# Two output planes for four in a mixture-of-experts kernel, with tokens of an expert pair merged on TensorE

## The chip, the cores and the metric

The kernel runs on one core of a Trainium2 chip. The metric is the device time of one execution in microseconds (us). Before the change the median of three runs is 544.85 us (544.37 to 545.66). In the profile the engines are PE (TensorE), DVE (VectorE), ACT (ScalarE), POOL (GpSimd) and SP (SyncE, which here only issues transfers).

## The reference

The input x has 8 x 512 tokens of 128 numbers. The layer is x + 0.5 FFN(norm(x)), then x + attention(norm(x)), then x + 0.5 FFN(norm(x)) again with the same weights. The attention is a causal linear one with 16 heads. The FFN is a mixture of 64 experts of width 88 and a shared expert of width 176; every token goes to its six best experts, and an expert takes only the first 64 tokens that come to it:

```python
_, idx = jax.lax.top_k(scores + gate_b, K)
...
xb = jnp.zeros((E, CAP, D), xf.dtype).at[se, pos].set(xf[tok], mode='drop')
h = jax.nn.silu(jnp.einsum('ecd,eid->eci', xb, w1)) * jnp.einsum('ecd,eid->eci', xb, w3)
yb = jnp.einsum('eci,edi->ecd', h, w2)
...
y = jnp.zeros_like(xf).at[tok].add(contrib * wf[:, None])
z = jax.nn.silu(xf @ ws1.T) * (xf @ ws3.T) @ ws2.T
return (y + z).reshape(shape)
```

## The kernel before

Every engine has its own list of instructions, written out by hand; they meet only in semaphores. The order within an engine is the order of the code, so an instruction that waits holds all that stand behind it on its engine.

One FFN stage (`ffn(f)`, f = 0 and 1) goes as follows. `norm` updates x (below), normalises it into A, and SP writes A to the table rows_d in DRAM, later the softmax scores beside it. `top` finds the six best experts of each token on DVE and makes the mask M (L988) of chosen experts. Then four quarters of the experts are looked up one after another: `scan` (DVE) and `differences` (PE) count the tokens of each expert, `table` (DVE) and `look_up` (PE, L718) find which token stands in which of an expert's 64 slots, and `slots` (DVE) writes the token numbers tok_i and the places put_i. In before all four quarters come ahead of the expert loop. ACT may copy the differences (DR) only when all rows have reached DRAM, since DR lies where A lay.

The expert loop has 32 steps; a step s is a pair of experts, with 64 slots each in partitions 0 to 63 and 64 to 127. It is a pipeline over the engines:

- POOL gathers the 128 rows of a pair from rows_d (L445), up to 15 pairs ahead of the put that it issues next.
- PE turns the rows (`xb_turn`, L736), multiplies them by w1 and w3 (`hidden` of the pair before, L745), and multiplies by w2 (`expert_out` of the pair before that, L754). ACT copies the turned rows (L547) and takes the silu (L553), DVE multiplies (`gate`, L1055) and weighs each half of the output with its score (`weigh`, L1076, two instructions).
- POOL adds the 128 weighed rows to DRAM (`add`, L431, an accumulating scatter, called a put below). One put may not meet the same address twice, and it waits for the put before the last. So there are four planes of the output in DRAM: two for the halves of a pair, two for even and odd steps. The planes are zeroed by SP from a tile of zeros.

In between, the shared expert is computed in eight groups of 512 tokens. A group has two pieces of hidden layer (L684: two products of 512 columns each; silu on ACT, L541; gate on DVE, L1064) and one of output (L697; `shared_add`, L1069, adds it to x). `shared_part(s)` says which piece stands in which step. The hidden pieces of the first two groups are computed ahead of the look-up and kept in PL; their output pieces stand in steps 3 and 5. The other six groups take steps 6 to 29: hidden, hidden, output, and a step without a shared piece. I call such a run of four steps a period.

After the loop SP reads the planes back in four groups of token tiles, and `norm`'s `update` adds the four planes to x on DVE (L924), group after group, before the statistics of the next norm, or before x is written out at the end.

SP's queue, in order: the input, twelve small weights, the four writes of rows_d, the four writes of scores, the zeroing of the planes. The expert weights (8.4 MB) are issued from ACT's queue during the first norm (`loads`, L493), at 15.98 us.

## Time and profile before

| | us |
|---|---|
| median of three runs | 544.85 |
| the profiled execution | 544.47 |
| its span | 542.4 |
| PE busy | 364.4 (67%) |
| DVE busy | 311.9 (58%) |
| POOL busy | 235.8 (43%) |
| ACT busy | 208.1 (38%) |
| first look-up of the first FFN, first expert loop to its last put | 57.5, 61 to 169 |
| attention | 209 to 344 |
| second expert loop, first gather to last put | 404 to 509 |
| reading of the planes and update at the end | 511 to 539 |

The profiled execution took 2.1 us more than its span, the time from the first to the last instruction. The stages have different limits, so the shares of the whole span say little; what counts is what each stage waits for. A row of the timeline gives the start, the duration, the engine, the line of the kernel and the operation; an "xN" is that many instructions merged into one row. A 32-bit matrix product appears as two matmul instructions. What an engine waited for stands in brackets at the row's end, with the idle time ahead of it.

### The profile page before, as it was taken

The page shows a single profiled execution, that of the slowest core. Times are in us where ns is not written, and L with a number is a line of the kernel's source. Part 1 is how long each engine was busy: PE and PEld are TensorE (multiplying, and loading weights), DVE is VectorE, ACT ScalarE, POOL GpSimd, SP SyncE. Part 2 cuts the span into 40 slices and gives each one's busy share as a digit, 9 for nine tenths or more (in the row PEclk, how much of TensorE's full clock was granted, in tenths as well). Part 3 has the DMA queues.
Part 4 walks back from the last instruction along what each step waited for, and adds up shares of the span by engine and source line. Part 5 has one row for each costly group of instructions (what it writes and reads, how often), then busy time and mean ns, then how long its engine had stood idle before and what let it go on. Part 6 is the DMA issues. An engine that isn't in the chain of part 4 may idle for free.

```text
span 542.4 us, 14686 instructions
## 1 busy us (share of the span) xinstructions
PE 364.4 (67%) x5808; PEld 269.3 (50%) x5812; DVE 311.9 (58%) x999; ACT 208.1 (38%) x543; POOL 235.8 (43%) x215
## 2 busy tenths in 40 slices
PE   0875489999970013498999999318737999999100
PEld 0851277666650012266787888218316856676000
DVE  6379544445450796342777776294986445445177
ACT  4963111222230037755666663159712122223000
POOL 7151475788874000303333333001517878886500
PEclk9996556999995555676999999756855589999655
DMA  6897992000112998000111111364300100010297
GB/s 209 336 268 173 326 359 60 8 8 8 8 7 91 426 384 337 2 2 2 39 39 39 39 39 39 91 238 123 73 1 15 18 7 6 8 7 7 75 426 274
DMA packets 48585, 62.64 MB, mean 115 GB/s; under 512 B 21572, under 2 KB 36119, under 8 KB 46030
## 3 DMA queue, kind: packets, MB, share of 16 engines
q1 hardware_dynamic: 35875, 51.86, 27.4%
q10 hardware_dynamic: 387, 8.65, 5.1%
q0 software_dynamic: 12288, 1.70, 3.1%
q8 instruction: 17, 0.28, 0.2%
q14 instruction: 18, 0.15, 0.1%
HBM read 39.53 MB, written 31.46 MB: 131 GB/s over the span
## 4 chain that ended last, share of the span: by engine, by line
PE 52%; DVE 20%; DMA 14%; ACT 7%; issue 3%; POOL 1%; SPq 1%; POOLq 0%; ACTq 0%; DVEq 0%
PE bank L697 7%; DMA rows_d<-A 7%; PE bank L745 6%; PE upper L831 5%; PE bank L684 5%; DVE X L924 5%; PE upper L684 4%; DMA Cb<-planes_d 4%; DVE Cb L1064 3%; PE upper L754 3%; ACT A L487 3%; ACT Cb L541 3%; DVE bn L929 3%; PE bank L788 2%; PE bank L847 2%
## 5 line engine op out<-in xcount | busy, mean ns | idle before, releaser
L431 POOL DMA_INDIRECT planes_d<-Bb,put_i x64 | 100.8, 1575 | 28.6 <-issue 13.1
L459 POOL TENSOR_TENSOR Bb<-Cb,chm 128x576 f32<-128x576 f32 x32 | 36.9, 1183 | 125.6 <-DVE Cb L1116 65.9
L445 POOL DMA_INDIRECT A<-rows_d,tok_i x64 | 67.4, 1054 | 48.4 <-DVE put_i L1035 29.8
L651 PE MATMUL bank<-ident,A 128*128 128x128 f32 x96 | 22.6, 413 | 84.1 <-ACT A L487 67.4
L651 PEld LDWEIGHTS bank<-ident,A 128*128 128x128 f32 x96 | 18.1, 220 | 87.1 <-ACT A L487 54.7
L1076 DVE TENSOR_SCALAR Bb<-upper,A 64x128 f32<-64x128 f32 x128 | 44.4, 347 | 1.3
L1064 DVE TENSOR_TENSOR Cb<-Cb,upper 88x512 f32<-88x512 f32 x24 | 16.4, 683 | 44.8 <-ACT Cb L541 44.8
L412 POOL TENSOR_TENSOR Bb<-Eb,st 128x512 f32<-128x512 f32 x8 | 8.3, 1042 | 67.8 <-DVE st L974 67.8
L745 PEld LDWEIGHTS bank<-ring,w1s 128*88 128x88 f32 x256 | 32.1, 182 | 8.7 <-issue 7.6
L684 PE MATMUL bank<-XT,ws1s 128*88 128x512 f32 x56 | 32.9, 672 | 3.8 <-DVE Cb L1064 3.8
L541 ACT ACTIVATE Cb<-bank 88x512 f32<-88x512 f32 x24 | 14.2, 592 | 55.2 <-PE upper L684 55.2
L745 PE MATMUL bank<-ring,w3s 128*88 128x64 f32 x256 | 34.3, 263 | 0.0
L745 PE MATMUL bank<-ring,w1s 128*88 128x64 f32 x256 | 33.0, 258 | 0.3 <-ACT ring L547 0.3
L754 PE MATMUL upper<-w2s,ring 88*64 88x128 f32 x256 | 30.7, 321 | 0.6 <-DVE ring L1055 0.6
L684 PE MATMUL upper<-XT,ws3s 128*88 128x512 f32 x56 | 30.7, 631 | 0.0
L831 PE MATMUL upper<-A,Bb 32*32 32x128 f32 x1024 | 30.2, 271 | 0.6 <-issue 0.6
L594 ACT ACTIVATE A<-Bb,hm 128x512 f32<-128x512 f32 x32 | 20.5, 711 | 23.5 <-PE upper L831 21.5
L745 PEld LDWEIGHTS bank<-ring,w3s 128*88 128x88 f32 x256 | 28.9, 178 | 0.0
L487 ACT ACTIVATE A<-X,st 128x128 f32<-128x128 f32 x72 | 28.6, 482 | 0.0
L924 DVE TENSOR_TENSOR X<-X,A 128x1024 f32<-128x1024 f32 x8 | 9.8, 1225 | 32.3 <-DMA A<-planes_d 32.1
L1055 DVE TENSOR_TENSOR ring<-ring,bank 88x128 f32<-88x128 f32 x64 | 18.0, 281 | 17.1 <-ACT ring L553 17.0
L697 PE MATMUL bank<-ws2s,Cb 88*128 88x128 f32 x192 | 24.6, 281 | 3.8 <-DVE Cb L1064 3.8
(162 smaller groups left out, 824.9 us busy)
## 6 DMA issues: line engine op xcount, KB each, us to landing
planes_d<-zeros SPq DMA_DIRECT2D x8, 2048.0 KB, 19.3
rows_d<-A SPq DMA_DIRECT2D x8, 512.0 KB, 4.1
A<-planes_d SPq DMA_DIRECT2D x4, 1024.0 KB, 5.8
PL<-planes_d SPq DMA_DIRECT2D x4, 1024.0 KB, 9.9
Bb<-planes_d SPq DMA_DIRECT2D x4, 1024.0 KB, 13.7
Cb<-planes_d SPq DMA_DIRECT2D x4, 1024.0 KB, 18.0
w1s<-in_w1T ACTq DMA_DIRECT2D x1, 2816.0 KB
w3s<-in_w3T ACTq DMA_DIRECT2D x1, 2816.0 KB
```

The source lines that it names most:

```text
L431: pool.indirect_dma_start(out=planes_d[f], in_=Y[:, s, :], in_offset=None, out_offset=bass.IndirectOffsetOnAxis(ap=put_i[:, s:s + 1], axis=0),
L445: pool.indirect_dma_start(out=GAT[:, t % RING, :], out_offset=None, in_=rows_d, in_offset=bass.IndirectOffsetOnAxis(ap=tok_i[:, t:t + 1], ...
L459: pool.tensor_tensor(out=VX[:, :, :, c, :].rearrange("p q h f -> p (q h) f"), in0=VN.rearrange("p q h f -> p (q h) f"), in1=chm[:, c:c + 1 ...
L487: ins = act.activation(A[:, i, :], X[:, i, :], ACT.Identity, bias=st[:, 1, i:i + 1], scale=st[:, 4, i:i + 1])
L651: ins = pe.transpose(bank[g % 2][:, (i % 4) * P:(i % 4 + 1) * P], A[:, i, :], ident[:, :])
L684: ins = pe.matmul(bank[bk][0:I, :], w[:, k * I:(k + 1) * I], XT[:, 512 * g:512 * g + 512], start=True, stop=True)
L697: ins = pe.matmul(bank[SHARED[0]][:, i * D:(i + 1) * D], hs(g)[k][:, i * P:(i + 1) * P], ws2s[:, k, :], start=(k == 0), stop=(k == 1))
L745: ins = pe.matmul(bank[2 + s % 2][0:I, cols], w[:, 2 * s + k, :], XBT[s % 2][:, CAP * k:CAP * k + CAP], start=True, stop=True)
L754: ins = pe.matmul(bank[(4, 7)[s % 2]][CAP * k:CAP * k + CAP, 0:D], GT[s % 2][:, CAP * k:CAP * k + CAP], w2s[:, 2 * s + k, :], start=True, ...
L831: ins = pe.matmul(bank[4 + g][CHUNK * c:CHUNK * c + CHUNK, q * P:(q + 1) * P] .rearrange("p (j t) -> p j t", j=4), KT[rows, t0:t0 + CHUNK] ...
L924: then(dve.tensor_tensor(xt, xt, PLANES[g].rearrange("p (i k d) -> p i k d", i=GI, k=4)[:, :, k, :], ALU.add))
L1076: ins = dve.tensor_scalar(Y[rows, s, :], bank[(4, 7)[s % 2]][rows, 0:D], GAT[rows, s % RING, col:col + 1], 0.5, ALU.mult, ALU.mult)
```

## The change

**Planes.** After expert_out the second half of a pair is compared with the first. `spread` (DVE) makes a diagonal of the first half's token numbers, `token_rows` (PE, a product with ones) copies them into partitions 64 to 127, and `match` (DVE, four operations) makes the 64 x 64 matrices SAME of equal tokens and moves put_i of a matched row out of bounds, so that the scatter leaves it out. In the loop `merge` (PE) multiplies SAME with the weighed second half, and `add_second` (DVE) adds the result to the first half. Each planes tensor has 2T rows instead of 4T, 4 MB instead of 8. The factor 0.5 moves from `weigh` to `update`, which has two fused multiply-adds for four additions. A step's rows reach the put one turn later, and the loop has 35 turns instead of 34.

**Order.** The first two quarters are looked up ahead of the loop; the products of the other two stand in its turns 0 to 2. POOL gathers at most 11 pairs ahead instead of 15. The hidden pieces that are computed early are now those of groups 6 and 7, and their output pieces stand in turns 32 and 33; groups 0 to 5 take turns 8 to 31.

**Transfers.** SP zeroes the first planes directly behind the small weights, ahead of the rows; the expert weights are issued from SP in quarters, the first behind the rows, the others behind the scores, and each quarter has its own semaphore.

**DVE ahead of the look-up.** The mask is made by comparing one tensor with a constant, not two tensors with each other. Four casts of constants stand behind the first norm instead of behind `top`.

The core of the difference:

```diff
+    AHEAD = 11
+    SPREAD, ROW_TURN, MATCH = (4, 10, 18), (5, 11, 19), (6, 11, 19)
...
-        PLANES = (A_flat, PL[:, :], Bb[:, 0:T], Cb[:, 0:T])
+        HP = T // 2
+        PLANES = (A_flat[:, 0:HP], A_flat[:, HP:T], PL[:, 0:HP], PL[:, HP:T])
...
-            if s in (3, 5):
-                return (s - 3) // 2, 2
-            g, k = divmod(s - 6, 4)
-            return (EARLY + g, k) if 0 <= g < NSH - EARLY and k < 3 else None
+            if NS <= s < NS + EARLY:
+                return NSH - EARLY + s - NS, 2
+            g, k = divmod(s - 8, 4)
+            return (g, k) if 0 <= g < NSH - EARLY and k < 3 else None
...
+            def load_experts(h):
+                ex = slice(HE * h, HE * h + HE)
+                for dst, src in ((w1s, w1T), (w3s, w3T), (w2s, w2T)):
+                    sp.dma_start(dst[:, ex, :], src[:, ex, :]).then_inc(w_in[h], 16)
+
+            sp.wait_ge(zero_set, 1)
+            clear_planes(sp, 0)
...
+                if f == 0:
+                    load_experts(0)
...
-                    ahead = min(NS, s + RING)
+                    ahead = min(NS, s + AHEAD)
...
+                            pe.wait_ge(same_ready, NQT * f + (2, 3, 3, 4, 4, 4)[g])
...
+                def token_rows(h):
+                    pe.wait_ge(rows_set, NQT * f + h + 1)
+                    if NQT * f + h:
+                        pe.wait_ge(same_ready, NQT * f + h)
+                    ss = slice(QSL * h, QSL * h + QSL)
+                    pe.matmul(bank[LOOK[1]][CAP:P, :], ones[:, :], ROWS[:, ss, :].rearrange("p s c -> p (s c)"),
+                              start=True, stop=True).then_inc(rows_ps, 1)
+
+                def merge(s):
+                    if s % QSL == 0:
+                        pe.wait_ge(same_ready, NQT * f + s // QSL + 1)
+                    pe.wait_ge(weighed, f * NS + s + 1)
+                    pe.matmul(bank[(4, 7)[s % 2]][0:CAP, D:2 * D], SAME[:, s, :], Y[CAP:P, s, :], start=True, stop=True)\
+                        .then_inc(merged, 1)
...
-                for s in range(NS + 2):
+                for s in range(NS + 3):
                     if s < NS:
                         xb_turn(s)
+                    if s >= 3:
+                        merge(s - 3)
                     if 1 <= s <= NS:
                         hidden(s - 1)
...
-                    for k in range(4):
-                        then(dve.tensor_tensor(xt, xt, PLANES[g].rearrange("p (i k d) -> p i k d", i=GI, k=4)[:, :, k, :], ALU.add))
+                    for k in range(2):
+                        then(dve.scalar_tensor_tensor(xt, PLANES[g].rearrange("p (i k d) -> p i k d", i=GI, k=2)[:, :, k, :], 0.5,
+                                                      xt, ALU.mult, ALU.add))
...
-                    return dve.tensor_tensor(M[:, :, tiles], RP[:, tiles, 0:NE].rearrange("p i e -> p e i"),
-                                             BI[:, tiles, 0:NE].rearrange("p i e -> p e i"), ALU.not_equal)
+                    return dve.tensor_scalar(M[:, :, tiles], RP[:, tiles, 0:NE].rearrange("p i e -> p e i"), -2.5e30, None,
+                                             ALU.is_le)
...
+                def match(h):
+
+                    ss = slice(QSL * h, QSL * h + QSL)
+                    dve.wait_ge(rows_ps, NQT * f + h + 1)
+                    then(dve.tensor_tensor(SAME[:, ss, :], bank[LOOK[1]][CAP:P, :].rearrange("p (s c) -> p s c", s=QSL),
+                                           sl[CAP:P, 1, ss].unsqueeze(2).broadcast_to([CAP, QSL, CAP]), ALU.is_equal))
+                    then(dve.tensor_reduce(sl[CAP:P, 0, ss], SAME[:, ss, :], AX, ALU.max))
+                    then(dve.scalar_tensor_tensor(sl[CAP:P, 0, ss], sl[CAP:P, 0, ss], float(T), sl[CAP:P, 1, ss], ALU.mult, ALU.add))
+                    dve.scalar_tensor_tensor(put_i[CAP:P, ss], sl[CAP:P, 0, ss], 2.0, plane0[CAP:P, ss], ALU.mult, ALU.add)\
+                        .then_inc(same_ready, 1)
...
+                def add_second(s):
+                    dve.wait_ge(merged, f * NS + s + 1)
+                    dve.tensor_tensor(Y[0:CAP, s, :], bank[(4, 7)[s % 2]][0:CAP, D:2 * D], Y[0:CAP, s, :], ALU.add).then_inc(y_sb, 1)
...
-                for s in range(NS + 2):
+                for s in range(NS + 3):
                     if 1 <= s <= NS:
                         gate(s - 1)
-                    if s >= 2:
+                    if s == 1:
+                        match(0)
+                    if s >= 3:
+                        add_second(s - 3)
+                    if 2 <= s < NS + 2:
                         weigh(s - 2)
```

On PE the loop begins like this before, in the order of the instruction list. L704 to L718 are differences and look_up of the last quarter, L736 the turning of a pair's rows, L745 hidden, L754 expert_out, L697 a shared output piece:

```order
L704 MATMUL upper<-Eb,before_b 128x16
L708 MATMUL upper<-Eb,step_b 128x512
L709 MATMUL upper<-Eb,next_b 128x512
L718 MATMUL upper<-A,Bb 64x33 x16
L736 MATMUL bank<-ident,A 128x128
L736 MATMUL upper<-ident,A 128x128
L745 MATMUL bank<-ring,w1s 88x64 x2
L745 MATMUL bank<-ring,w3s 88x64 x2
L736 MATMUL bank<-ident,A 128x128
```

And now, from the third quarter on, whose first product is L738 (L742 and L743 are its others, L754 its look_up, L793 token_rows, L773 the turning, L784 hidden):

```order
L773 MATMUL bank<-ident,A 128x128
L738 MATMUL upper<-Eb,before_b 128x16
L742 MATMUL bank<-Eb,step_b 128x512
L743 MATMUL bank<-Eb,next_b 128x512
L754 MATMUL bank<-A,Bb 64x33 x16
L793 MATMUL upper<-Eb,ones 64x512
L773 MATMUL upper<-ident,A 128x128
L784 MATMUL bank<-ring,w1s 88x64 x2
L784 MATMUL bank<-ring,w3s 88x64 x2
L738 MATMUL upper<-Eb,before_b 128x16
```

The products of the last two quarters and token_rows now stand between the first turns.

On DVE the same place reads so before; L1055 is gate, L1076 weigh, L1061 the gates of an early shared group, L1031 to L1035 slots of the last quarter:

```order
L1031 TENSOR_SCALAR top<-upper,c_of_p 128x256
L1032 TENSOR_REDUCE sl<-top 128x8
L1033 TENSOR_TENSOR sl<-sl,upper 128x8
L1034 CAST tok_i<-sl 128x8
L1035 SCALAR_TENSOR_TENSOR put_i<-sl,plane 128x8
L1055 TENSOR_TENSOR ring<-ring,bank 88x128 x2
L1076 TENSOR_SCALAR Bb<-upper,A 64x128 x2
L1061 TENSOR_TENSOR PL<-PL 88x512 x2
```

And now, from the first gate (L1136) on: match (L1114 to L1118), slots of the third quarter (L1098 to L1102), the second gate:

```order
L1136 TENSOR_TENSOR ring<-ring,bank 88x128
L1114 TENSOR_TENSOR Eb<-upper,sl 64x512
L1116 TENSOR_REDUCE sl<-Eb 64x8
L1117 SCALAR_TENSOR_TENSOR sl<-sl 64x8
L1118 SCALAR_TENSOR_TENSOR put_i<-sl,plane 64x8
L1098 TENSOR_SCALAR top<-bank,c_of_p 128x256
L1099 TENSOR_REDUCE sl<-top 128x8
L1100 TENSOR_TENSOR sl<-sl,bank 128x8
L1101 CAST tok_i<-sl 128x8
L1102 SCALAR_TENSOR_TENSOR put_i<-sl,plane 64x8
L1136 TENSOR_TENSOR ring<-ring,bank 88x128
```

Nine operations stand between the first gate and the second. In the middle of the loop, where a step has no shared piece, PE's list is now the following; L800 is merge, L808 expert_out, L718 and the lines after it a hidden piece of the next group:

```order
L731 MATMUL bank<-ws2s,Cb 128x128 x8
L773 MATMUL upper<-ident,A 128x128
L800 MATMUL upper<-Bb,Eb 64x128
L784 MATMUL bank<-ring,w1s 88x64 x2
L784 MATMUL bank<-ring,w3s 88x64 x2
L808 MATMUL upper<-w2s,ring 64x128 x2
L773 MATMUL bank<-ident,A 128x128
L800 MATMUL upper<-Bb,Eb 64x128
L784 MATMUL bank<-ring,w1s 88x64 x2
L784 MATMUL bank<-ring,w3s 88x64 x2
L808 MATMUL upper<-w2s,ring 64x128 x2
L718 MATMUL bank<-XT,ws1s 88x512
```

Before, the same rows stood there without the two of the merge.

## Rows read from the trace of the kernel before

**Rows 1.** windows of the second loop and the attention: us; busy us of each engine; clock; DMA

```profile
209.00:344.00 135.00, 117.10 (x4229) 92.14 (x4229) 78.69 (x173) 82.53 (x138) 36.85 (x32) 0.88 0.15 44
...
414.00:433.00 19.00, 18.98 (x106) 16.66 (x105) 8.70 (x23) 2.96 (x11) 15.04 (x14) 0.50 0.08 12
433.00:499.00 66.00, 62.25 (x439) 41.61 (x439) 31.61 (x86) 17.66 (x57) 53.02 (x39) 0.97 0.09 8
```

**Rows 2.** timeline, POOL, second loop: start us, us, engine, line, operation [idle before <-releaser]

```profile
403.92 1.08 POOL L445 DMA_INDIRECT A<-rows_d,tok_i  x1 [12.37 <-DVE put_i L1035]
...
439.45 1.05 POOL L445 DMA_INDIRECT A<-rows_d,tok_i  x1 [0.30 <-issue]
440.81 1.59 POOL L431 DMA_INDIRECT planes_d<-Bb,put_i  x1 [0.31 <-issue]
...
508.60 1.55 POOL L431 DMA_INDIRECT planes_d<-Bb,put_i  x1 [0.30 <-issue]
```

**Rows 3.** timeline, PE, ACT and DVE, one period of four steps, second loop

```profile
449.04 1.09 PE L684 MATMUL bank<-XT,ws1s 128*88 128x512 f32 x2 [0.32 <-DVE Cb L1064]
...
451.65 0.68 DVE L1064 TENSOR_TENSOR Cb<-Cb,upper 88x512 f32<-88x512 f32 x1 [1.84 <-ACT Cb L541]
...
452.39 2.05 PE L697 MATMUL bank<-ws2s,Cb 88*128 88x128 f32 x16 [0.32 <-DVE Cb L1064]
...
455.45 0.33 PE L736 MATMUL bank<-ident,A 128*128 128x128 f32 x1
...
455.62 0.46 PE L745 MATMUL bank<-ring,w1s 128*88 128x64 f32 x4
...
456.42 0.27 ACT L553 ACTIVATE ring<-bank 88x128 f32<-88x128 f32 x1 [0.33 <-PE bank L745]
...
456.69 1.09 PE L684 MATMUL bank<-XT,ws1s 128*88 128x512 f32 x2
...
456.93 0.71 DVE L1076 TENSOR_SCALAR Bb<-upper,A 64x128 f32<-64x128 f32 x2
...
460.04 1.09 PE L684 MATMUL bank<-XT,ws1s 128*88 128x512 f32 x2 [0.32 <-DVE Cb L1064]
```

**Rows 4.** timeline, end of the kernel

```profile
511.37 0.81 SPq L324 DMA_DIRECT2D A<-planes_d  x2
...
518.62 5.00 DVE L924 TENSOR_TENSOR X<-X,A 128x1024 f32<-128x1024 f32 x4 [13.86 <-DMA A<-planes_d]
...
534.23 5.00 DVE L924 TENSOR_TENSOR X<-X,Cb 128x1024 f32<-128x1024 f32 x4 [0.24 <-DMA Cb<-planes_d]
```

**Rows 5.** timeline, DVE: last cast of the first stage, last mask of the second

```profile
49.96 0.42 DVE L1010 CAST seg<-Bb 128x512 bf16<-128x512 f32 x1
...
396.00 1.10 DVE L988 TENSOR_TENSOR Bb<-Cb 128x512 bf16<-128x512 f32 x1
```

**Rows 6.** timeline, PE: the first look-up of either stage

```profile
57.51 1.16 PE L718 MATMUL bank<-A,Bb 128*64 128x33 bf16 x16 [4.57 <-ACT A L534]
...
400.33 1.15 PE L718 MATMUL bank<-A,Bb 128*64 128x33 bf16 x16 [0.78 <-DVE Bb L1023]
```

**Rows 7.** timeline, POOL, first loop, the first put

```profile
85.66 1.63 POOL L431 DMA_INDIRECT planes_d<-Bb,put_i  x1 [4.41 <-DMA planes_d<-zeros]
```

**Rows 8.** timeline, PE, two look-ups of the second stage

```profile
404.91 1.15 PE L718 MATMUL upper<-A,Bb 128*64 128x33 bf16 x16 [2.43 <-DVE Bb L1023]
...
408.38 1.15 PE L718 MATMUL bank<-A,Bb 128*64 128x33 bf16 x16 [1.33 <-DVE Bb L1023]
```

**Rows 9.** timeline, a step of the second loop at half clock

```profile
415.00 0.42 PE L736 MATMUL bank<-ident,A 128*128 128x128 f32 x1
...
416.59 0.27 ACT L553 ACTIVATE ring<-bank 88x128 f32<-88x128 f32 x1 [0.86 <-PE bank L745]
...
417.11 0.48 PE L736 MATMUL upper<-ident,A 128*128 128x128 f32 x1
```

**Rows 10.** timeline, PE, the first wide shared product of the second loop

```profile
432.92 2.01 PE L684 MATMUL bank<-XT,ws1s 128*88 128x512 f32 x2
```

138 lines of the change are left out of this document (91 added, 47 removed).

## The prediction

> **What bounds the kernel now.** I read the busy tenths and the granted clock of the page first, then the table of stages, then the chain of waits, and then the timeline of one expert loop, engine by engine. The reader is to see two things. In the expert loops TensorE (PE) is busy almost without a break: 18.98 of 19 us at half clock, then 62.25 of 66 us at a mean granted clock of 0.97 [rows 1]. GpSimd (POOL) is no less full: it issues its first gather at 403.92 and its last put starts at 508.60 [rows 2]. One gather costs 1.05 + 0.30 us, one put 1.59 + 0.31 us while both alternate, so 3.25 us for a step, and 1.86 us (1.55 + 0.31) once the gathers are used up. PE runs through four steps in 460.04 - 449.04 = 11.0 us, 2.75 us each [rows 3]. So POOL falls behind during the first half and is hardly idle: what PE alone gains in a loop is not gained. Behind each loop stands the reading of the planes, with sixteen additions on VectorE (DVE). At the end of the kernel these are fully exposed: reads issued at 511.37, first addition at 518.62, last group begun at 534.23 and 5.00 us long [rows 4].
>
> **The smaller planes.** A group has two additions instead of four. Four take 5.00 us [rows 4], so two take 2.5. The fused multiply-add has the same element count and two inputs; I give it the same time. In the middle update DVE is the engine that is waited for, since it also makes the statistics: four groups give 4 x 2.5 = 10.0 us. The first group arrives 518.62 - 511.37 = 7.25 us after the issue for 2 MB; the fourth, for 8 MB, at 534.23, so 2 MB cost (534.23 - 518.62) / 3 = 5.2 us. With half the bytes the first group comes 2.6 us earlier. Middle: -12.6. At the end the last group then starts about 4.65 + 3 x 2.6 = 12.5 us after the issue instead of 22.9, and is 2.5 us shorter: -12.9, of which I take -12.5, because the output writes still run beside the reads. Bounds for the two together: -20 (the update becomes bound by transfers) to -27.
>
> **The front of both FFN stages.** The mask line L988 takes 1.10 us with two strided inputs; a contiguous cast of the same size, one input, took 0.42 [rows 5]. Its replacement has one input and the same strides: between 0.42 and 1.10. I take 0.6, that is 0.5 less for each of four, all on DVE's path: -2.0 a stage, bounds 0 and -2.8.
> By the Trainium skill (VectorE: DVE Perf Modes, The perf-mode tier table) a one-source fp32 operation in SBUF runs at twice the rate of one with two tensors; that would give the full -2.8 a stage. No row here shows it for strided fp32 input.
> In the first stage the look-up began at 57.51, in the second at 400.33 [rows 6]. The rest of that stage stands 342.8 us earlier too, but in the first stage scan and look-up are pushed apart by the wait for rows_d: with the distance of the second stage (400.33 less the end of the masks at 397.1: 3.2) it would have started at 53.7. That wait of 3.8 us goes when weights no longer compete with the rows, and so do the four casts ahead of the scans (1.0 us, the last of them in [rows 5]), which now lie in a gap of DVE. The zeroing is half as large and comes first, so the 4.41 us for which the first put waited [rows 7] go; they are worth 3.3 at the loop's end, not more, because POOL had slack of 1 us there. What is late next is the scores: issued at once, with half the bytes ahead of them, they are not.
>
> **The expert loop, second stage.** This is where the change costs.
> (a) Two quarters of the look-up leave the path ahead of the loop; a quarter took 408.38 - 404.91 = 3.47 us [rows 8]. PE enters the loop at about 407.0 (first gather issued at 403.92, some 2.5 us to landing on the page), not at 412.9. POOL gains nothing: its first gather hangs on the first quarter, which doesn't move.
> (b) Every step now has a loop over engines in it. merge(s-3) stands ahead of hidden(s-1) in PE's order and waits for the weighing which DVE did in the step before, behind gate and add_second. In a step without shared piece: hidden starts at 455.62, silu at 456.42 (+0.80), weighing at 456.93 (+0.51) with 0.71 to its end; add_second before it adds 0.2, the semaphore 0.06, the merge 0.19 (as one of the two out-products). 0.80 + 0.51 + 0.20 + 0.71 + 0.06 + 0.19 = 2.47 us, where such a step takes 456.69 - 455.45 = 1.24 now [rows 3]. At half clock the silu starts 1.59 us behind the turn, 1.4 behind hidden, so the step is 1.4 + 0.51 + 0.2 + 0.71 + 0.06 + 0.3 = 3.2 us instead of 417.11 - 415.00 = 2.11 [rows 9]. In a step with a shared piece PE has 1.8 us of wide products over the chain, and the next wide product waits for the shared gate anyway (456.69 to 460.04, 3.35 us, with 0.32 idle [rows 3]): there the merge is hidden.
> (c) Start: eight steps of 3.2 = 25.3; the moved products (two quarters of about 2.2: 1.15 and the differences ahead, [rows 8]) 4.4; one token_rows product at half clock 1.7 (half of a pair like that at 432.92, [rows 10]); and 1.5 for DVE, which has match(0), slots(2), table(3) and slots(3) between its gates. 407.0 + 32.9 = 439.9 for the first wide shared product; it was 432.92 [rows 10]: +7.0.
> (d) Then five full periods up to the last shared output: each gains one step of 1.24 -> 2.47 and some hundredths more where the output piece is followed by a merge: +1.41, so 7.1. At steps 12 and 20 PE waits for match, four DVE operations behind the weighing (0.68 as L1064, [rows 3], the reduction as much, two small ones: 1.85 us), 0.65 each: 1.3. The other two token_rows lie in the stall.
> (e) End: two output pieces of 2.05 us [rows 3] now lie in steps 32 and 33, each with shared_add ahead of add_second on DVE, instead of plain steps: +3.1.
> Sum on PE and DVE: 7.0 + 8.4 + 3.1 = 18.5. Before, POOL's last put started 3.8 us behind its data; now it follows them at once: -3.7. The loop ends 14.8 us later, less 2.0 for the masks: **+12.8**.
> POOL's own floor: put 0 at about 421, 21 x 3.25 + 10 x 1.86 = 86.9 us to the last, so 507.8 against 508.60. It isn't the bound any more.
> Cost of (b) to (e), from below: if the merge wait were covered everywhere, POOL's floor, -1; from above: 3 us more for DVE's queue in the start and 0.3 more per step of semaphore time, about +21.
>
> **First stage.** 14.8 - 2.0 - 3.8 - 1.0 - 3.3 = **+4.7**.
>
> **Sum.** Profiled execution 544.47 (span 542.4 and 2.1 around it; 0.4 below the median of 544.85). 544.5 + 4.7 - 12.6 + 12.8 - 12.5 = 536.9. I say 537.
>
> **Rivals.**
> A. *The merge chain is covered and POOL is the bound.* For it: POOL's 3.25 us a step is above the 3.1 that I get for PE. Then both loops end at POOL's floor: second -0.9, first about -9, updates -25: 510. Against it: the order of the two engines, which puts the merge ahead of the next hidden product. Half-covered cases lie between 515 and 530. Chance 0.20.
> B. *The clock.* The wide shared products carried PE from half to full clock: through 414 to 433 PE was busy 18.98 of 19 us with narrow products and had 0.50; the level rose only after 432.92 [rows 1, 10]. They now come later and with 1.2 us idle once in four steps. At half clock a period of four is about 3 x 5.9 + 3.2 = 20.9 us against 12.4: 8.5 us for each period lost. One lost in each loop gives 554; the whole gain of 7.6 is used up from the first one on. Against it: in the attention stage PE was busy 117.10 of 135 us and had a mean clock of 0.88 [rows 1]. Chance 0.13.
> The Trainium skill (TensorE: Matmul & The Clock Gate, Part 1: The HAM clock gate) says that the gate passes half or all of the pulses by how busy the array has lately been, so more idle time speaks for B; by that rule alone, with PE at 88% in the new period, no time can be given, and the trace agrees in so far as the level fell in every longer pause.
> C. *The first stage's front does not move* (4 MB of zeros now stand ahead of the rows on the same queue and hold them as long as the weights did): +3.8, 541. Zeros of 8 MB and 1 MB of scores took from 57 to 85.66 [rows 7], so 4 MB take some 13 us and are done 30 us before the rows are needed. Chance 0.05.
> D. *DVE's queue costs more than I gave it* (spread, match and the shared gates delay gate and weighing in most steps, not in four): 0.5 us a step over 64 steps is +30 at most, and 8 us of it cancel the gain: slower, about 550. Against it: DVE's work in a period is 4 x (0.28 + 0.20 + 0.71) + 2.1 = 6.9 of 12.4 us. Chance 0.07.
> Forecast, 530 to 544: 0.55.
>
> **How the numbers follow.** This kernel can be told from no change by about 0.2%, 1.1 us. Slower: nearly all of B and D, 0.19. Same: the edges between these cases and the forecast, 0.04. Faster: 0.77. Range: from 523 (half of A) to 549 (half of B and D).
>
> **What would show it.** Right: PE's idle time ahead of the merge line is about 1.2 us once in four steps, put down to DVE's weighing, and a period of 12.4 us; the first wide shared product about 33 us behind the loop's start; put 31 within 0.5 us of add_second(31); two additions a group and about 4.7 us from the read's issue to the first of them. Wrong: a period near 11, POOL without gaps (A), a granted clock of 0.5 in the middle of a loop (B), a look-up at 57 us (C), or waits of DVE's own operations ahead of the gates (D).

## The result, and the profile after

The changed kernel is slower. Its median is 567.3 us over 10 runs (562.23 to 571.14), that of the kernel before beside it 543.92 us over 10 runs (539.61 to 545.66); the ratio is 1.0433, with a 95% interval of 1.0395 to 1.0471. The prediction was 537 us, faster. The profiled execution took 567.38 us and has a span of 565.6, against 542.4.

I cut both spans at GpSimd's first gather and last put of each loop, since these four marks exist in every kernel of this case:

| us | before | after | change | predicted |
|---|---|---|---|---|
| start to first gather | 61.1 | 54.3 | -6.8 | -6.8 |
| first loop | 108.0 | 142.7 | +34.8 | +11.5 |
| last put to first gather of the second stage | 234.8 | 215.1 | -19.8 | -14.6 |
| second loop | 104.7 | 131.6 | +27.0 | +14.8 |
| last put to the end | 33.8 | 21.9 | -11.9 | -12.5 |
| span | 542.4 | 565.6 | +23.2 | -7.6 |

Outside the loops the first stretch came as predicted, the last within 0.6 us, and the middle 5.2 us better. The two loops cost 61.7 us, not 26.3: the whole miss of 31 us is there, with 35.4 in the loops and 4.6 back outside. That the first stretch agrees to 0.1 us is in part luck: the experiments below with the same front have their first gather between 52.05 and 54.74.

The table of stages, for the loop's start, its middle and its end, then the tail of the first loop and the attention (columns as in [rows 1]):

```profile
412.00:450.80 38.80, 30.28 (x171) 19.09 (x172) 21.42 (x63) 5.77 (x19) 25.01 (x21) 0.54 0.07 10
450.80:498.00 47.20, 45.84 (x282) 26.52 (x280) 26.63 (x76) 10.52 (x33) 36.68 (x28) 0.97 0.08 9
498.00:545.00 47.00, 41.35 (x268) 26.85 (x267) 19.91 (x58) 8.18 (x26) 24.21 (x17) 0.89 0.05 4
183.00:199.00 16.00, 11.96 (x54) 9.67 (x54) 4.49 (x14) 1.56 (x2) 6.21 (x4) 0.53 0.02 2
204.00:344.00 140.00, 108.20 (x3800) 84.83 (x3802) 91.88 (x238) 90.51 (x157) 36.89 (x32) 0.84 0.23 76
```

In [rows 1] TensorE had no idle time in the narrow part and a mean clock of 0.97 from 433 to 499. Now it is idle 8.5 of the first 38.8 us, nearly full in the middle, and then idle 5.65 of 47 us with the clock at 0.89. The loop's end in the first stage runs at 0.53.

Where [rows 3] show a period of the second loop at full clock, the trace of the changed kernel has this, for TensorE, VectorE and ScalarE. L773 turns the rows, L800 is the merge, L784 hidden, L808 expert_out, L1159 weigh, L1165 add_second:

```profile
476.25 0.33 PE L773 MATMUL bank<-ident,A 128*128 128x128 f32 x1
476.30 0.28 DVE L1136 TENSOR_TENSOR ring<-ring,bank 88x128 f32<-88x128 f32 x1 [0.85 <-ACT ring L584]
476.50 0.28 DVE L1165 TENSOR_TENSOR Bb<-upper,Bb 64x128 f32<-64x128 f32 x1
476.70 0.71 DVE L1159 TENSOR_SCALAR Bb<-upper,A 64x128 f32<-64x128 f32 x2
477.46 0.43 PE L800 MATMUL upper<-Bb,Eb 64*64 64x128 f32 x2 [0.88 <-DVE Bb L1159]
477.82 0.53 PE L784 MATMUL bank<-ring,w1s 128*88 128x64 f32 x4
...
478.59 0.44 PE L808 MATMUL upper<-w2s,ring 88*64 88x128 f32 x4
478.70 0.27 ACT L584 ACTIVATE ring<-bank 88x128 f32<-88x128 f32 x1 [1.80 <-PE bank L784]
478.96 1.09 PE L718 MATMUL bank<-XT,ws1s 128*88 128x512 f32 x2
...
480.75 0.27 PE L773 MATMUL upper<-ident,A 128*128 128x128 f32 x1
480.95 0.43 PE L800 MATMUL upper<-Bb,Eb 64*64 64x128 f32 x2
481.31 0.53 PE L784 MATMUL bank<-ring,w1s 128*88 128x64 f32 x4
...
482.44 1.09 PE L718 MATMUL bank<-XT,ws1s 128*88 128x512 f32 x2
```

The loop over engines is there, as predicted: the merge waits 0.88 us for the weighing (L1159), and the plain step takes 478.96 - 476.25 = 2.71 us (2.47 predicted, 1.24 before). But the second merge, which waits for nothing, isn't free either: 0.36 us pass from its start to hidden's, and it begins 0.20 behind the turn where hidden began 0.10 behind it. That is 0.46 us a step, not 0.19.

The wait doesn't come behind all of the six plain steps of a loop. Behind turns 11 and 19 token_rows (L793, 1.07 us) fills it. It is 0.88 us behind turns 15, 23 and 27 (merges at 125.82, 152.68 and 169.10 in the first loop, 477.46, 504.32 and 520.72 in the second), and 1.14 us behind turn 31 (183.96 and 535.59).

GpSimd in the second loop, the counterpart of [rows 2]: first gather, first put, then the loop's end.

```profile
412.08 1.09 POOL L478 DMA_INDIRECT A<-rows_d,tok_i  x1 [11.35 <-DVE put_i L1102]
432.64 1.63 POOL L464 DMA_INDIRECT planes_d<-Bb,put_i  x1 [5.49 <-issue]
...
513.75 1.57 POOL L464 DMA_INDIRECT planes_d<-Bb,put_i  x1 [3.61 <-DVE Bb L1165]
...
543.71 1.55 POOL L464 DMA_INDIRECT planes_d<-Bb,put_i  x1 [1.03 <-DVE Bb L1165]
```

GpSimd has idle time before puts of the loop's end and is released there by add_second (L1165). It isn't the bound, so rival A is out.

TensorE at the start of the two loops, for [rows 6, 8 and 10]. The first two rows are of the first stage, the others of the second:

```profile
63.35 0.48 PE L773 MATMUL bank<-ident,A 128*128 128x128 f32 x1 [6.95 <-DMA A<-rows_d,tok_i]
...
75.73 1.15 PE L754 MATMUL upper<-A,Bb 128*64 128x33 bf16 x16 [3.56 <-DVE Bb L1090]
...
414.51 0.45 PE L773 MATMUL bank<-ident,A 128*128 128x128 f32 x1 [0.29 <-DMA A<-rows_d,tok_i]
...
427.43 1.15 PE L754 MATMUL upper<-A,Bb 128*64 128x33 bf16 x16 [3.62 <-DVE Bb L1090]
...
444.60 0.69 PE L800 MATMUL upper<-Bb,Eb 64*64 64x128 f32 x2 [0.48 <-DVE Bb L1159]
...
448.16 0.68 PE L800 MATMUL upper<-Bb,Eb 64*64 64x128 f32 x2 [0.47 <-DVE Bb L1159]
...
450.76 2.01 PE L718 MATMUL bank<-XT,ws1s 128*88 128x512 f32 x2
```

Two things show. The first gather of the first stage, issued at 54.28, releases TensorE at 63.35, 9.07 us later; in the second stage it takes 414.51 - 412.08 = 2.43. And a step at half clock takes 448.16 - 444.60 = 3.56 us (3.2 predicted). The last look_up waits 3.6 us for table (L1090), which stands in VectorE's queue behind match, slots and the gates.

The clock, in the second loop and at the end of the first: TensorE around one wait of each.

```profile
503.12 0.33 PE L773 MATMUL bank<-ident,A 128*128 128x128 f32 x1
504.32 0.43 PE L800 MATMUL upper<-Bb,Eb 64*64 64x128 f32 x2 [0.88 <-DVE Bb L1159]
504.68 0.85 PE L784 MATMUL bank<-ring,w1s 128*88 128x64 f32 x4
505.32 0.79 PE L784 MATMUL bank<-ring,w3s 128*88 128x64 f32 x4
```
```profile
183.96 0.68 PE L800 MATMUL upper<-Bb,Eb 64*64 64x128 f32 x2 [1.14 <-DVE Bb L1159]
184.58 0.85 PE L784 MATMUL bank<-ring,w1s 128*88 128x64 f32 x4
```

Behind the wait of 0.88 us at 504.3 the same product takes 0.85 us where it took 0.53 at full clock: the level fell from 2.4 to 1.2 GHz. The same wait at 477.46 did not bring it down, nor did the 1.14 us at 535.59. In both loops the level outlasts the first of the three waits of 0.88 us and falls behind the second and the third. In the second loop the output pieces (L731) start at 459.07, 472.66, 485.93, 499.52, 515.92 and 530.78: periods of 13.6, 13.3, 13.6, 16.4 and 14.9 us. The first loop has the same five periods. Each time the level came back with the next wide product or two, so a fall costs 3.1 or 1.6 us of a period. Behind 183.96 no hidden pieces follow, the level stays low, and from the sixth output piece to the last put the first loop needs 17.8 us (179.16 to 197.00), the second 12.9 (530.78 to 543.71). So rival B took place, late in each loop.

The end, where [rows 4] show four additions a group:

```profile
551.72 2.48 DVE L992 SCALAR_TENSOR_TENSOR X<-A,X 128x1024 f32<-128x1024 f32 x2 [8.77 <-DMA A<-planes_d]
...
559.96 2.48 DVE L992 SCALAR_TENSOR_TENSOR X<-PL,X 128x1024 f32<-128x1024 f32 x2 [0.43 <-DMA PL<-planes_d]
```

Two fused additions take 2.48 us as taken (2.5), the first group comes 5.26 us behind the read issued at 546.46 (4.65 predicted), and the last one 13.5 (12.5). The masks (for [rows 5]) read so:

```profile
404.65 0.62 DVE L1063 TENSOR_SCALAR Bb<-Cb 128x512 bf16<-128x512 f32 x1
```

Now 0.62 us against 1.10, where I took 0.6: a factor of 1.8. The Trainium skill (VectorE: DVE Perf Modes, The perf-mode tier table) has a one-source fp32 operation at twice the rate of one with two tensors. By that, as an estimate, the mask would take 0.55 us; measured, with this strided input, it takes 0.62. The full 2.8 us a stage of the prediction were more than a factor of two gives (four times 0.55, 2.2): they used the 0.42 of the contiguous cast.

The gain in the middle that I had not predicted is 5.2 us, and it lies in the attention: from its first product with wqkv to the first addition of its result to x it takes 126.50 us, against 131.83. Half as many bytes of zeros are written beside it. But e2 (below) writes no more zeros than the changed kernel and is slow there all the same. The stretch in the changed kernel, in the kernel before and in e2:

```profile
235.59:362.09 126.50, 110.43 (x4220) 87.52 (x4220) 76.36 (x161) 73.63 (x121) 36.89 (x32) 0.92 0.14 34
```
```profile
220.07:351.90 131.83, 114.72 (x4220) 90.58 (x4220) 76.12 (x161) 73.73 (x121) 36.85 (x32) 0.89 0.13 32
```
```profile
206.10:336.91 130.81, 113.98 (x4220) 90.36 (x4220) 76.25 (x160) 73.65 (x121) 36.86 (x32) 0.89 0.13 32
```

The work is the same, the DMA share within 0.01; what differs is the granted clock. The eleven kernels of this case with 4 MB of zeros take 125.3 to 130.8 us here, the three with 8 MB (before, e3, e7) 130.4 to 133.4. So the zeros are not shown to be the cause, and a few us of any comparison below can be the attention's.

### The profile page after: what moved, and what is told of

Read it like the earlier page. It is cut to its first block, busy times and chain, and to the rows that moved or that the text cites. A ratio compares the mean times of both kernels' runs of the same rounds, so it can differ in the third digit from the quotient of the medians.

```text
span 565.6 us, 15083 instructions
## 1 busy us (share of the span) xinstructions
PE 417.5 (74%) x5952; PEld 284.8 (50%) x5956; DVE 320.6 (57%) x1087; ACT 208.9 (37%) x543; POOL 239.6 (42%) x216
## 4 chain that ended last, share of the span: by engine, by line
PE 61%; DVE 23%; DMA 7%; ACT 5%; issue 3%; SPq 1%; POOLq 0%; DVEq 0%; ACTq 0%
PE bank L784 9%; PE bank L731 6%; PE bank L718 5%; PE upper L899 5%; PE upper L800 4%; PE upper L718 4%; PE upper L808 3%; ACT A L520 3%; DVE Bb L1159 2%; DVE Cb L1061 2%; DVE bn L998 2%; PE bank L684 2%; PE bank L691 2%; PE bank L856 2%; PE bank L915 2%
## 5 line engine op out<-in xcount | busy, mean ns | idle before, releaser
L464 POOL DMA_INDIRECT planes_d<-Bb,put_i x64 | 103.4, 1616 | 86.7 <-DVE Bb L1165 49.8
L1136 DVE TENSOR_TENSOR ring<-ring,bank 88x128 f32<-88x128 f32 x64 | 18.2, 285 | 65.3 <-ACT ring L584 65.1
L1159 DVE TENSOR_SCALAR Bb<-upper,A 64x128 f32<-64x128 f32 x128 | 44.2, 345 | 1.3 <-PE upper L808 0.4
L584 ACT ACTIVATE ring<-bank 88x128 f32<-88x128 f32 x64 | 17.5, 273 | 70.8 <-PE bank L784 70.6
L1147 DVE TENSOR_TENSOR Cb<-Cb,upper 88x512 f32<-88x512 f32 x24 | 16.4, 683 | 45.9 <-ACT Cb L572 45.9
L800 PE MATMUL upper<-Bb,Eb 64*64 64x128 f32 x128 | 31.8, 334 | 11.6 <-DVE Bb L1159 11.6
L784 PE MATMUL bank<-ring,w1s 128*88 128x64 f32 x256 | 39.3, 286 | 0.0
L718 PE MATMUL bank<-XT,ws1s 128*88 128x512 f32 x56 | 36.6, 740 | 0.9 <-DVE put_i L1118 0.9
L784 PEld LDWEIGHTS bank<-ring,w1s 128*88 128x88 f32 x256 | 30.6, 187 | 13.1 <-issue 11.7
L784 PE MATMUL bank<-ring,w3s 128*88 128x64 f32 x256 | 36.0, 272 | 0.0
L718 PE MATMUL upper<-XT,ws3s 128*88 128x512 f32 x56 | 33.4, 682 | 0.0
L808 PE MATMUL upper<-w2s,ring 88*64 88x128 f32 x256 | 32.7, 340 | 0.0
L784 PEld LDWEIGHTS bank<-ring,w3s 128*88 128x88 f32 x256 | 30.5, 187 | 0.0
L800 PEld LDWEIGHTS upper<-Bb,Eb 64*64 64x64 f32 x128 | 13.7, 150 | 32.3 <-issue 16.0
```

Source lines behind the costliest of these rows:

```text
L464: pool.indirect_dma_start(out=planes_d[f], in_=Y[:, s, :], in_offset=None, out_offset=bass.IndirectOffsetOnAxis(ap=put_i[:, s:s + 1], axis=0),
L718: ins = pe.matmul(bank[bk][0:I, :], w[:, k * I:(k + 1) * I], XT[:, 512 * g:512 * g + 512], start=True, stop=True)
L784: ins = pe.matmul(bank[2 + s % 2][0:I, cols], w[:, 2 * s + k, :], XBT[s % 2][:, CAP * k:CAP * k + CAP], start=True, stop=True)
L800: pe.matmul(bank[(4, 7)[s % 2]][0:CAP, D:2 * D], SAME[:, s, :], Y[CAP:P, s, :], start=True, stop=True)\
L808: ins = pe.matmul(bank[(4, 7)[s % 2]][CAP * k:CAP * k + CAP, 0:D], GT[s % 2][:, CAP * k:CAP * k + CAP], w2s[:, 2 * s + k, :], start=True, ...
L1159: ins = dve.tensor_scalar(Y[rows, s, :], bank[(4, 7)[s % 2]][rows, 0:D], GAT[rows, s % RING, col:col + 1], None, ALU.mult)
```

## The experiments

The theories. **1**: the merge's place ahead of hidden makes a loop over the engines, and that carries most of the loops' cost. **B**: part of the cost is clock, lost in the waits of that loop. **3**: the first gathers of the first loop share the DMA engines with 6.3 MB of weights (nine transfers of 704 KB; the expectations say 6.2). **4**: VectorE's queue delays the start. **5**: the shared pieces come later than they need to. Against them: the merge and the comparison cost what they cost wherever they stand (their own time on TensorE and VectorE), or VectorE's order is what matters.

**e1, both orders swapped.** On TensorE `merge(s - 3)` moves behind `expert_out(s - 2)`, on VectorE `add_second(s - 3)` behind `weigh(s - 2)`:

```diff
-                    if s >= 3:
-                        merge(s - 3)
                     if 1 <= s <= NS:
                         hidden(s - 1)
...
                         expert_out(s - 2)
+                    if s >= 3:
+                        merge(s - 3)
...
-                    if s >= 3:
-                        add_second(s - 3)
                     if 2 <= s < NS + 2:
                         weigh(s - 2)
+                    if s >= 3:
+                        add_second(s - 3)
```

> The changed kernel, but on PE merge(s-3) stands behind expert_out(s-2), and on DVE add_second(s-3) behind weigh(s-2). Theory 1, the loop over the engines: hidden(s-1) no longer waits behind the merge for DVE's weighing, so the 0.88 us of idle PE in a turn without a shared piece and the idle at half clock in the first eight turns go, and with them the drops of the clock that they cause: 567 falls to about 550. Rival, the products themselves (0.46 us of PE in each of 64 turns, 29 us in all, and the moved look-ups): the order hardly matters, 562 or more.

Measured: 532.64 us, ratio to the kernel before 0.9792 (0.9734 to 0.985). The span is 529.4 us, 36 below the changed kernel's. The direction is theory 1's, and it is twice the gain that I had written down.

**e2, no merge.** The merge and add_second are left out, so the matched second halves are missing in the output; the comparison stays. GpSimd's put now waits for the weighing, and at the first step of a quarter for match.

```diff
-                    if s >= 3:
-                        merge(s - 3)
...
-                    if s >= 3:
-                        add_second(s - 3)
```

> The changed kernel without merge and add_second (the second halves' matched rows are dropped, so that part of the sum is left out); spread, token_rows and match stay. Theory 1 expects the whole price of the merge path: 64 x 0.46 us of PE and the waits behind it, about 567 - 30 - 8 = 530, with a period of 11 us again. Rival, the beginning of the loop (comparison and look-ups between the first turns) and the transfers: 550 or more remain.

Measured: 520.29 us, ratio 0.9558 (0.9499 to 0.9618). Of the 47 us by which it stands below the changed kernel, e1 has 35 with all the merges still in place. The merges' own work, at their better place, is thus worth 12 us in 64 steps; their place, with what it does to the clock, 35. The 530 that I expected was 10 us too high.

**e3, no comparison.** Spread, token_rows, match, merge and add_second go, and four planes with four additions come back; the transfers, the look-ups in the turns and the place of the shared pieces stay as changed.

```diff
-                count(plane0[k * CAP:(k + 1) * CAP, :], 0, [[0, NS // 2], [1, 2]], 0)
+                count(plane0[k * CAP:(k + 1) * CAP, :], k, [[0, NS // 2], [2, 2]], 0)
...
-                    for k in range(2):
+                    for k in range(4):
```

> The changed kernel with four planes and no comparing or merging at all (its schedule of shared pieces, look-ups, transfers and DVE front kept): the other half of the change. Both updates grow back by 12.4 + 11.9 us. If the loops are as in the run without merge but free of match, spread and token_rows, about 545: no gain over the kernel before, so the new order alone is worth nothing. If the order of look-ups and shared pieces is itself the loss: above 555. If it is a gain: 535.

Measured: 533.79 us, ratio 0.979 (0.9734 to 0.9845). Its loops take 107.7 and 103.6 us, as before the change (108.0 and 104.7). So neither the look-ups in the turns nor the later shared pieces lengthen the loops by themselves. The slow first gather is in e3 too: TensorE waits 6.58 us for it, to 63.25, and the first loop is 4.1 us longer than the second, although the wait for the zeros [rows 7] is gone. What is left of the 61.7 us comes with the comparison and the merge. My 545 was 11 us too high. The time is near the 535 that I gave for a gain by the order, but the loops are no shorter; 6.4 of its 9.1 us of span lie ahead of the first gather.

**e4, a filler.** In the plain turns, other than 11 and 19, TensorE gets one product of 512 columns, whose result nobody reads, where it waits for the weighing:

```diff
                     elif part:
                         shared_out(part[0])
+                    elif 8 <= s < NS and s not in ROW_TURN:
+                        pe.matmul(bank[SHARED[1]][:, 0:512], ident[:, :], XT[:, 0:512], start=True, stop=True)
```

> The changed kernel with one more product of 512 columns (two passes, about 0.9 us at full clock) in the turns 15, 23, 27 and 31, into a bank that nobody reads then. PE's idle time in these turns is filled. Clock theory: the level no longer falls at 152, 170, 183, 504 and 521 us, which cost about 3 + 1.5 + 6 us in the first loop and 3 + 1.5 in the second: 567 falls to about 555 in spite of more work. Rival, the falls have nothing to do with this idle time: 567 to 570.

Measured: 558.43 us, ratio 1.0258 (1.0199 to 1.0317), about 9 us below the changed kernel although it does more. The plain turn and the table of a stretch in which the changed kernel's clock was down:

```profile
495.31 1.12 PE L839 MATMUL upper<-XT,ident 128*128 128x512 f32 x2
496.27 0.27 PE L773 MATMUL bank<-ident,A 128*128 128x128 f32 x1
496.52 0.43 PE L800 MATMUL upper<-Bb,Eb 64*64 64x128 f32 x2
```
```profile
504.00:512.00 8.00, 8.00 (x62) 5.67 (x63) 4.24 (x13) 1.62 (x7) 3.49 (x3) 1.00 0.07 6
```

The filler stands where the wait was, and the clock stays at 1.00 where the changed kernel had this in the same stretch:

```profile
504.00:512.00 8.00, 7.68 (x29) 4.01 (x29) 2.05 (x6) 1.03 (x3) 5.22 (x4) 0.57 0.08 5
```

All its periods are 13.3 or 13.6 us, and both loops end 12.9 us behind the sixth output piece. The loops are 9.5 and 4.8 us shorter than the changed kernel's: that is the clock's part. The medians differ by less, 8.9 us: e4's attention took 130.0 us (changed 126.5), and its profiled execution is the fastest of its four. The Trainium skill (TensorE: Matmul & The Clock Gate, Part 1: The HAM clock gate) ties the level to how busy the array has lately been; so a kernel that computes more can be faster, and this run agrees.

**e5 and e6, one order each.** e5 swaps only TensorE's order, e6 only VectorE's (the first and the second half of e1's diff).

> Only TensorE's order is swapped: the merge stands behind expert_out; on VectorE add_second still stands ahead of weigh. Theory 1 (the loop over the engines runs through the merge ahead of the hidden product): the swap on PE alone opens it, because the merge of a turn then waits for a weighing that was due a turn earlier; most of the 35 us that both swaps gave against the changed kernel, so 533 to 540 us. Theory 2 (VectorE's order carries it: add_second waits for the merge and holds the weighing): little is gained, 555 to 567 us.

> Only VectorE's order is swapped: weigh stands ahead of add_second; on TensorE the merge still stands ahead of the hidden product. Theory 1: hidden, silu, gate, weighing and merge still form the loop, and only add_second's 0.2 to 0.3 us leave it in the turns without a shared piece: 560 to 567 us. Theory 2: most of the 35 us come back, 533 to 540 us.

Measured: e5 531.12 us, ratio 0.9764 (0.9714 to 0.9815); e6 561.33 us, ratio 1.0352 (1.0297 to 1.0407). TensorE's order carries all of it: e5 is as fast as e1. VectorE's order alone gives 6.0 us by the medians, with intervals that overlap, and nothing on top of e5. The trace of e5 in a plain step, up to the next wide product:

```profile
453.47 0.33 PE L773 MATMUL bank<-ident,A 128*128 128x128 f32 x1
453.64 0.46 PE L784 MATMUL bank<-ring,w1s 128*88 128x64 f32 x4
453.79 0.70 DVE L1159 TENSOR_SCALAR Bb<-upper,A 64x128 f32<-64x128 f32 x2
453.93 0.48 PE L784 MATMUL bank<-ring,w3s 128*88 128x64 f32 x4
454.34 0.44 PE L808 MATMUL upper<-w2s,ring 88*64 88x128 f32 x4
454.70 0.43 PE L800 MATMUL upper<-Bb,Eb 64*64 64x128 f32 x2
455.06 1.09 PE L718 MATMUL bank<-XT,ws1s 128*88 128x512 f32 x2
```

No bracket is left in this step. The merge finds its data weighed, the weighing at 453.79 runs beside hidden, and the plain step is 1.59 us instead of 2.71: 1.24 and the merge's 0.36. Its periods are 11.7 us, the 11.0 of before and two merges: in the two steps with a hidden piece the merge costs nothing here. The two periods with token_rows and match take 13.0.

**e7, the fronts alone.** The kernel before, four planes and its own loop, with the changed transfers, mask and casts:

```diff
+            sp.wait_ge(zero_set, 1)
+            clear_planes(sp, 0)
...
+                if f == 0:
+                    load_experts(0)
...
-                    return dve.tensor_tensor(M[:, :, tiles], RP[:, tiles, 0:NE].rearrange("p i e -> p e i"),
-                                             BI[:, tiles, 0:NE].rearrange("p i e -> p e i"), ALU.not_equal)
+                    return dve.tensor_scalar(M[:, :, tiles], RP[:, tiles, 0:NE].rearrange("p i e -> p e i"), -2.5e30, None,
+                                             ALU.is_le)
```

> The kernel before, with its four planes and its order of the loop, but with the changed kernel's transfers, mask comparison and place of the four casts. My prediction's terms: masks -2.0 us in either stage, rows no longer waiting for weights -3.8, casts -1.0; the zeroing of 8 MB now stands ahead of the rows on one queue. If the fronts are worth what I took and the first loop keeps its length: 545 - 2.0 - 2.0 - 3.8 - 1.0 - 3 = about 533. Rival (the weights behind the scores share the DMA engines with the first gathers, and 8 MB of zeros ahead of the rows): the first loop gives back 5 us or more, 538 to 545.

Measured: 533.75 us, ratio 0.981 (0.9767 to 0.9854). The first gather is at 54.29 and the last put of the first loop at 159.04, 10.0 us earlier than before. This part of the change is worth about 10 us by itself. Its first gather is as slow as the changed kernel's, but hardly hurts, as TensorE's first turn of rows shows:

```profile
60.00 1.15 PE L723 MATMUL upper<-A,Bb 128*64 128x33 bf16 x16 [1.37 <-DVE Bb L1030]
63.03 0.48 PE L742 MATMUL bank<-ident,A 128*128 128x128 f32 x1 [1.88 <-DMA A<-rows_d,tok_i]
```

The gather issued at 54.29 is waited for until 63.03, but two look-ups (L723, at 56.48 and 60.00) with their differences lie in that time, and 1.88 us of idle are left of the changed kernel's 6.95. So it took two parts of the change together to expose the gather: the weights behind the scores made it slow, and the look-ups that moved into the turns took its cover away. In e3, which has both parts and no merge, 6.58 us are left. The first loop takes 104.7 us here, less than the 108.0 of before. Of the masks' 2.0 us in the second stage only 0.6 show in the distance between the loops, because the attention took 1.5 us more (133.36, at a granted clock of 0.87); from its end to the first gather it is 49.99 us, against 52.02.

**e8 and e12, the weights wait.** One line ahead of the last three quarters of the expert weights, in e8 on top of e1, in e12 on the changed kernel:

```diff
                 if f == 0:
+                    sp.wait_ge(gathered[3], 16)
                     for h in range(1, NQT):
                         load_experts(h)
```

> Both orders swapped as in e1 (532.6 us), and the last three quarters of the expert weights (6.2 MB) are issued only when the fourth gather of the first loop has landed. Theory 3 (these weights share the DMA engines with the first gathers, whose first took 9.02 us in the changed kernel): the first gathers come back to 2.5 us each, the first loop begins 6 us earlier: about 527 us. Rival (the gathers are slow for another reason, or the delayed weights hold the ninth pair): 532 or more.

> The changed kernel (567.3 us) with one addition: the last three quarters of the expert weights are issued only when the fourth gather of the first loop has landed; the order of the merge stays as changed. Theory 3: the first gathers take 2.5 us each for about 8, and the 6.1 us by which the first loop's start lies behind the second's go: 561 us. If the granted clock's falls in the first loop depend on where the loop's idle times lie, the time can move by another 8 us either way (one period at half clock, 22.3 against 13.5 us): 553 to 569. Rival (no contention): 567.

Measured: e8 526.31 us, ratio 0.9693 (0.9665 to 0.9721), 6.3 below e1; e12 560.44 us, ratio 1.0279 (1.0226 to 1.0332), 6.9 below the changed kernel. The turn that waits for the first gather in e12:

```profile
54.48 1.23 POOL L479 DMA_INDIRECT A<-rows_d,tok_i  x1 [11.46 <-DVE put_i L1103]
...
56.86 0.47 PE L774 MATMUL bank<-ident,A 128*128 128x128 f32 x1 [0.26 <-DMA A<-rows_d,tok_i]
```

It is released 2.38 us after the issue, not 9.07. Theory 3 holds. In e8 its size is clean: the first loop is 6.2 us shorter than e1's. In e12 the falls of the clock moved as well: the first loop is 11.4 us shorter than the changed kernel's (131.3, with no fall at its end), the second 2.1 longer (133.8, with one at its end), so that the 6.9 us are a sum of both.

**e9, e10 and e11: what is left in the start.** All three have e5's order and e8's wait. e9 looks up all four quarters ahead of the loop; e10 has the shared pieces two turns earlier; e11 has both.

```diff
-                for h in range(2):
+                for h in range(NQT):
                     differences(h)
                     look_up(h)
```
```diff
-    SPREAD, ROW_TURN, MATCH = (4, 10, 18), (5, 11, 19), (6, 11, 19)
+    SPREAD, ROW_TURN, MATCH = (4, 8, 16), (5, 9, 17), (5, 9, 17)
...
-            if NS <= s < NS + EARLY:
-                return NSH - EARLY + s - NS, 2
-            g, k = divmod(s - 8, 4)
+            if NS - 2 <= s < NS - 2 + EARLY:
+                return NSH - EARLY + s - (NS - 2), 2
+            g, k = divmod(s - 6, 4)
```

> TensorE's merge behind expert_out (e5) and the expert weights held back (e8); in addition all four quarters are looked up ahead of the loop again, so that no look_up and no slots stand between its first gates. Without this addition I take 525 us (e8 526.3, and e5 stood 1.5 us below e1). Theory 4 (VectorE's queue of match, slots and table between the first gates delays the start, the +2.7 us that the first wide product came late in the changed kernel): the start loses its waits, but two quarters (3.5 us each) come back to the path ahead of the loop: 522 to 528 us. Rival (the look-ups in the turns are free): +7 us a loop, 535 to 540 us.

> As the kernel I take as 525 us (merge behind expert_out, weights held back), with the shared pieces in turns 6 to 29 as in the kernel before, the two early groups' output pieces in turns 30 and 31 and the comparisons moved to turns 5, 9 and 17. Theory 5 (the first wide products lift the clock; every turn at half clock costs about 1 us more, and output pieces in turns 32 and 33 lie behind the last gather): -2 us a loop for the start, -2 for the end: 517 to 522 us. Rival (GpSimd's 3.25 us a step bounds the loop once the merge is out of the way): 524 to 526 us.

> The additions of the two other kernels of this call together: all look-ups ahead, shared pieces from turn 6. If theories 4 and 5 hold and act on different places, the two differences add up: 515 to 524 us. If both shorten the same start, it is not below the better of the two.

Measured: e9 523.89 us, ratio 0.9628 (0.9583 to 0.9674); e10 526.28 us, 0.9653 (0.9601 to 0.9704); e11 525.75 us, 0.9665 (0.9619 to 0.9712). The intervals overlap, and with e8's too, so none of the additions is shown to gain. Moving the look-ups into the turns is thus not shown to gain anything: e9's rival, which had 535 to 540, is out. In e10 my expectation of 517 to 522 fell and its rival held. e11 isn't below the better of the two. GpSimd in e10, ahead of its last gathers:

```profile
470.71 1.59 POOL L465 DMA_INDIRECT planes_d<-Bb,put_i  x1 [0.31 <-DMA planes_d<-Bb,put_i]
472.61 1.05 POOL L479 DMA_INDIRECT A<-rows_d,tok_i  x1 [0.30 <-issue]
473.96 1.59 POOL L465 DMA_INDIRECT planes_d<-Bb,put_i  x1 [0.31 <-issue]
```

It alternates gather and put with no more than 0.31 us between them, 3.25 us a step, from 454 to 482: the bound of [rows 2] is back, and work that TensorE finishes sooner waits for it. Behind 486 the gaps of 1.6 to 1.8 us return, and there TensorE or the landing of earlier puts is late; which of the two I didn't settle.

The loops of the kernels side by side, from the profiled executions:

| us | first loop | second loop | span |
|---|---|---|---|
| before | 108.0 | 104.7 | 542.4 |
| changed | 142.7 | 131.6 | 565.6 |
| e4 filler | 133.2 | 126.8 | 553.1 |
| e6 VectorE's order | 141.1 | 127.6 | 557.6 |
| e5 TensorE's order | 121.6 | 116.9 | 531.8 |
| e8 both orders, weights wait | 116.5 | 117.5 | 524.7 |
| e9 TensorE's order, weights wait, look-ups ahead | 115.8 | 115.8 | 521.7 |
| e7 before with the new fronts | 104.7 | 104.8 | 531.9 |
| e3 no comparison | 107.7 | 103.6 | 533.3 |
| e12 changed, weights wait | 131.3 | 133.8 | 559.1 |

e9 beats both kernels: 3.7% below the one before.

## Why the prediction was wrong

What stood outside the loops was right: the front of the first stage (-6.8 measured, -6.8 as the sum of its terms, which were not tried apart), the masks' price, the two updates (-12.4 in the middle, -11.9 at the end, against -12.6 and -12.5). The 5.3 us of the attention were in no term; they came with a higher granted clock there. Rival C didn't happen. The mechanism in (b) was right as well: the loop over the engines exists, at the place named, released by the instruction named, and e5 shows it to be the cause. The errors are sizes, and one term that was left out (the gathers). All of them lie in the loops, and they add up in one direction.

- **Step (b) and (d), the merge at 0.19 us and hidden beside a shared piece.** I took the merge for one of two out-products. It costs 0.46 us of TensorE a step, 0.36 to the next product and 0.10 between turn and merge. By the trace the period grows from 11.0 to 13.3: the plain step +1.47 (1.24 to 2.71, predicted +1.23), the output step +0.53 (472.66 to 476.25 is 3.59, before 455.45 - 452.39 = 3.06; 0.18 predicted), the two hidden steps +0.14 each (3.35 to 3.49, 0 predicted). That is +2.28 against +1.41. "there the merge is hidden" are the words that failed. With 13.6 in the two periods of token_rows, and without the clock, five periods come to 67.0 us for 63.4 (five of 12.4, and 1.3 for the waits for match): 3.6 us in each loop. The two with token_rows hold no wait for the weighing, but the product that fills it and a wait for match cost more than that.
- **Step (e), the end.** From the sixth output piece to the last put the second loop needs 12.9 us (530.78 to 543.71). The prediction had 11.6: 12.2 before, +3.1, -3.7. That is 1.3 in each loop.
- **Step (c), the start.** A half-clock step is 3.56 us, not 3.2, and VectorE's queue holds the last look_up for 3.6 us. The first wide product was 45.5 us behind the end of the scans' masks, where my sum had 42.8: +2.7 in each loop. The wait of the last look_up is rival D's mechanism, in the start and not in most steps. Eight steps of 3.2 are also 25.6 and not 25.3, which changes nothing.
- **The clock, rival B.** I gave it 0.13 and priced a lost period at 8.5 us. No whole period was lost: the periods with a fall take 16.4 and 14.9 us where I had 20.9, and the long one is the end of the first loop (4.9 us). What was wrong was to treat it as all or nothing, and as an accident outside the forecast: the 1.2 us of idle once in four steps were in my own forecast, and the level fell two or three times a loop. e4's loops put it at 9.5 and 4.8 us, and the trace says the same: 3.1 + 1.6 + 4.9 = 9.6 and 3.1 + 1.6 = 4.7.
- **The first stage's gathers.** I costed the new order of transfers only by the waits that it removed. The 6.3 MB that now stand behind the scores meet the first gathers: 9.07 us for the first instead of 2.4. e8 gives 6.3 us. Nor did I ask what the look-ups that I took out of the path ahead of the loop had been covering. No rival had either.

Together: clock 14.3, weights 6.2 (the first output piece stands 53.15 us behind the first gather in the first loop, 46.99 in the second), periods 7.2, start 5.4, end 2.6. That is 35.7 us for the 35.4 that the loops cost beyond the prediction. The first two are shown by runs; the other three are read from the trace.

Was the idea of the change bad? The planes' saving is real: 24 us in the updates. With the merge at its better place (e8) the loops cost 21 us more than before, so the saving hardly pays: e5 (0.9714 to 0.9815) and e7 (0.9767 to 0.9854), which has no merging at all, can't be told apart. Only with the weights' wait (e8 to e11) does the merged version stand below e7, and e7 with that wait wasn't run.

## What to carry to other kernels

An instruction that waits for data from other engines belongs behind all work of its own turn that doesn't need it: moving one small product behind hidden and expert_out on one engine was worth 36 us here, 14 of them the clock's, and swapping the consumers' order as well was worth nothing. Price a small product by the pitch to the next one in a row of the same shape, and don't call it hidden until every kind of step has been counted for slack. Where a forecast itself creates a regular idle time on TensorE, the fall of the clock belongs in the forecast, not among the rivals; and of a bulk transfer that is moved ask whom it now meets, of work that is moved what wait it had been hiding.

## What the runs showed of the hardware

- Of three equal waits of 0.88 us in a loop, the granted clock outlasted the first and fell behind the second and the third, in both loops (477.46 no; 504.32 and 520.72 yes). A useless product of 1.12 us ahead of each kept it up in both loops.
- A 64x64 by 64x128 fp32 product costs 0.36 us to the next product at full clock (454.70 to 455.06 in e5) and 0.62 at half (183.96 to 184.58). That is as much as the two products of 88x64 by 88x128 of an expert pair (454.34 to 454.70).
- A gather of 128 rows took 2.4 us from issue to release with no bulk load beside it (412.08 to 414.51) and 9.07 beside 6.3 MB of weights from SyncE's queue.
- The same 4220 matmul instructions of the attention took 125.3 to 133.4 us in the fourteen profiled executions, at mean granted clocks from 0.92 down to 0.87.
